# Attention and binary feed-forward on eight cores: V projections into the two score slots, the late Q and K projections from the ramp into rounds 2 to 6

## The chip, the cores and the metric

One Trainium2 chip; the program runs on 8 cores at once, each on its own half of one batch's queries. The metric is the device time of the slowest core in microseconds, median of the runs of a kernel. No core talks to another.

## What is computed

The reference, cut to what matters:

```
xn = layernorm(x)                                # x: 4 x 2048 x 256
q, k, v = xn@Wq+bq, xn@Wk+bk, xn@Wv+bv           # 16 heads of 16
energy = q k^T + bias_table[clip(i - j + 2047, 0, 498)]
att = softmax(energy / (16 * clip(temperature, 0.1, 10))) @ v
h = gelu(xn @ (a1 * sign(w1))^T + b1)            # 1024 wide, a1 = mean |w1| of a row
out = x + (att @ Wp + bp) + h @ (a2 * sign(w2))^T + b2
```

## The kernel before

Two cores share a batch; each takes every second token as its 1024 queries (two chunks of 512, `QCHUNKS`), and all 2048 tokens as keys (four chunks, `CHUNKS`). The attention goes in 32 rounds (`ROUNDS`): 16 heads, two query chunks each.

A round has two halves of work that belong to different heads in time. The first is the softmax maximum: 16 units (`max`), each one matmul of 48 rows on a 512-wide PSUM bank (L506) and one reduction on VectorE (L925; L922 with the bias added, four per head, in the round of the first query chunk). The second comes about a round later: the 16 score tiles of 128 keys by 512 queries, two by two (`exp`): scores (L527, in the first query chunk's last four tiles with bias matmuls, L534), one exponential of two banks on ScalarE (L724), and per four tiles, called a quad here, a PV step (`pv`, eight matmuls of 32 columns, L550). GpSimd splits float32 values into pairs of float16 and adds the parts; SyncE issues all DMAs.

The eight PSUM banks are shared out: 0 to 2 for the maxima (`MAX_BANKS`, in order of "place"), the pairs 3-4 and 5-6 as a ring of two slots for the scores (`RING_BANKS`), 7 for PV. TensorE may issue a maximum only when VectorE has finished the one three places earlier (`max_slot`), and fill a ring slot only when ScalarE has emptied the one two places earlier (`ring_slot`).

The order of the work is a list that every engine walks: `schedule()` gives each step a time in units (two maxima are one unit, `SPAN` = 8 units are a round) and sorts. Engines take the steps that are theirs in this order and wait on semaphores; no engine passes over a step. Before the list stands a prologue: layer norm, transposition, and six projections of heads 0 to 7 (`EARLY`). Of the list matter here:

- `v`, eight steps, each the V projection of 256 tokens: twelve matmuls of 256 columns (L484), one ScalarE copy (L713). Before, at units 0.8, 1.8, ... 7.8, in four banks, 4 to 7, under the semaphores prep_ready and prep_taken.
- `late`, six steps, each the K or Q projection of a 512-token chunk for heads 8 to 15: six matmuls of 512 columns (L462), two ScalarE operations (L695), one on GpSimd (L1098). They use a ring slot. Before, at 9.0, 10.5, ... 16.5. What needs them first is the load of head 8's stack, near unit 110.
- `signs` and `magnitudes`: sign and absolute value of W1 and W2 on ScalarE (L751, L753), sums on GpSimd (L1125). `alpha` at 13.7: matmuls that finish those sums (L578, L580), also in a ring slot. `scales` at 16.1: VectorE works out scales from them (L958 to L969).
- `exp` from 14.5 on, `pv` from 18.2 on (four quads a round, 2 units apart).
- `hidden` and `y`: the feed-forward layer (L589, L590 and L600, L601), in two blocks from unit 68 and 132 on.

The first two places of the ring also wait until all projections that use banks 4 to 7 are taken (`PREP`).

Of the kernel before, what the change touches and what calls it, by code (L numbers as in the profile page):

```python
# [20 lines left out]
BATCH, TOKENS, EMB = 4, 2048, 256  # L21
HEADS = 16
# [10 lines left out]
CHUNKS = TOKENS // CHUNK  # L33
# [34 lines left out]
RING_BANKS = (3, 5)  # L68
# [5 lines left out]
EARLY = [("k", 0), ("q", 0), ("k", 2), ("k", 1), ("k", 3), ("q", 1)]  # L74
# [1 line left out]
FIRST_LOADS = [2 * sum(1 + (EARLY[i][0] == "q") for i in range(len(EARLY)) if FIRST_OF[i] == f) for f in range(3)]  # L76

LATE = [("k", c) for c in range(CHUNKS)] + [("q", c) for c in range(QCHUNKS)]
PREP = len(EARLY) + 2 * CHUNKS

EXP_LAG, TURN_LAG, PV_LAG, SUM_LAG, END_SUM_LAG = 5.5, 2.2, 2.7, 8.2, 4.7

V_AT, V_BY, LATE_AT, LATE_BY = 0.8, 1.0, 9.0, 1.5


def schedule():

    steps = []  # L90
    for u in range(UNITS * ROUNDS):
        steps.append((u / 2, "max", u))
    for h in range(ROUNDS):
        steps.append((SPAN * (h + 1) - 0.4, "peak", h))
        made = SPAN * (h + 1) + EXP_LAG
        for quad in range(QUADS):
            steps.append((made + 2 * (quad + 1) + PV_LAG, "pv", h, quad))
        made += 2 * QUADS + PV_LAG
        steps += [(made + 0.1, "att", h), (made + (SUM_LAG if h < ROUNDS - QCHUNKS else END_SUM_LAG), "sum", h)]
    for i in range(2 * CHUNKS):  # L100
        steps.append((V_AT + V_BY * i, "v", i))
    for n in range(HEADS):

        ready = 12 if n < SLOTS else SPAN * (2 * (n - SLOTS) + 3) + EXP_LAG + 1
        if n > 1:
            steps.append((ready, "stack", n))
        if n:
            steps.append((13 if n == 1 else 2 * SPAN * n - 9 + EXP_LAG - 5.5, "bias", n))
    steps.append((0.2, "split_w", "v"))
    steps += [(-0.5, "signs", 0), (4.5, "signs", 1), (2.5, "magnitudes", 0), (8.2, "magnitudes", 1)]  # L110
    steps.append((SPAN * 2 + 0.1, "scales"))
    special = [(SPAN * (h + 1) + TURN_LAG, "turn", h) for h in range(ROUNDS)]
    special += [(LATE_AT + LATE_BY * i, "late", i) for i in range(len(LATE))]
    special += [(13.7, "alpha")]
    for f in range(QCHUNKS):
        at = SPAN * (9 + 8 * f) + 0.2
        for m in range(HT):
            group, i = divmod(m, HT // 2)
            if m % 2 == 0:
                special.append((at + 2 * SPAN * group - 4 + 0.1 * i, "hidden", f, (m, m + 1)))  # L120
            steps.append((at + 2 * SPAN * group + SPAN * (i // 2) + 0.01 * i, "split", f, m))

        out_at = at + 3 * SPAN + 5 if f == 0 else SPAN * ROUNDS + 1.2
        steps += [(out_at + 1.3 * t, "y", f, t) for t in range(TPC)]
        steps.append((out_at + 1.3 * TPC, "base", f))

    end = SPAN * ROUNDS + EXP_LAG + 2 * QUADS + PV_LAG
    steps += [(end - SPAN + 0.6, "o_turn", 0, 0), (end - SPAN + 1.2, "o_turn", 1, 0)]
    steps += [(end - SPAN + END_SUM_LAG + 2.1, "o_turn", 0, 1)]
    for j in range(2):  # L130
        steps += [(end - SPAN + END_SUM_LAG + 3.2 + 1.5 * j + 0.1 * k, "project", 0, j, k) for k in range(KT)]
    steps += [(SPAN + EXP_LAG + (t + PAIR) / 2, "exp", (t, t + 1)) for t in range(0, TILES * ROUNDS, PAIR)]

    out, ring, maxima = [], 0, 0
    for _, kind, *args in sorted(steps + special, key=lambda s: s[0]):
        if kind in ("exp", "late", "alpha", "hidden"):
            args = [ring] + args
            ring += 1
        elif kind in ("max", "turn", "y", "sum", "o_turn") or kind == "project" and args[-1] == 0:
            args = [maxima] + args  # L140
            maxima += 1
        elif kind == "project":
            args = [maxima - 1] + args
        out.append((kind, args))

    last = QCHUNKS - 1
    out += [("project", [maxima + 1 + j, last, j, 0]) for j in range(2)] + [("o_turn", [maxima, last, 1])]
    out += [("project", [maxima + 1 + j, last, j, 1]) for j in range(2)]
    return out


STEPS = schedule()

EXP_DONE = {t: a[0] + 1 for k, a in STEPS if k == "exp" for t in a[1]}
# [15 lines left out]
def at_least(engine, sem, value):  # L170

    if value > 0:
        engine.wait_ge(sem, value)


def build(nc, x, wq, bq, wk, bk, wv, bv, wp, bp, tab, temperature, w1t, b1, w2t, b2, out):
    with ExitStack() as ctx:
        def sb(name, shape, dt=F32):
            return ctx.enter_context(nc.sbuf_tensor(name, shape, dt))

        def sem(name):
            return ctx.enter_context(nc.semaphore(name))
# [10 lines left out]
        scale = sb("scale", [P, 1])  # L193
# [10 lines left out]
        v_factor = sb("v_factor", [P, 1])  # L204
# [70 lines left out]
        ps = ctx.enter_context(nc.psum_tensor("ps", [P, 8, CHUNK], F32))  # L275
# [15 lines left out]
        prep_ready, prep_taken = sem("prep_ready"), sem("prep_taken")  # L291
# [9 lines left out]
        ring_ready, ring_taken = sem("ring_ready"), sem("ring_taken")  # L301
# [137 lines left out]
        def _(pe):  # L439
# [30 lines left out]
                at_least(pe, prep_taken, i - 3)  # L470
                project_qk(4 + i % 4, what, c, 0).then_inc(prep_ready, 1)

            def values(i):

                c, j = divmod(i, 2)
                item = len(EARLY) + i
                pe.wait_ge(w_split, len(SPLIT_ORDER))
                at_least(pe, prep_taken, item - 3)
                terms = ((w_high, xt_high), (w_high, xt_low), (w_low, xt_high))
                todo = [(k, w, xs) for k in range(KT) for w, xs in terms]  # L480
                for t in range(2):
                    cols = slice((2 * j + t) * P, (2 * j + t + 1) * P)
                    for at, (k, w, xs) in enumerate(todo):
                        last = pe.matmul(ps[:, 4 + item % 4, t * EMB:(t + 1) * EMB], xs[:, c, k, cols], w[:, 2, k, :],  # L484
                                         start=at == 0, stop=at == len(todo) - 1)
                last.then_inc(prep_ready, 1)

            def max_slot(place):

# [20 lines left out]
            def ring_slot(place):  # L510

                if place < 2:
                    pe.wait_ge(prep_taken, PREP)
                at_least(pe, ring_taken, place - 1)
# [124 lines left out]
            for kind, args in STEPS:  # L639
                if kind == "max":  # L640
                    max_unit(*args)
                elif kind == "exp":
                    scores(*args)
                elif kind == "pv":
                    times_v(*args)
                elif kind == "sum":
                    sum_att(*args)
                elif kind == "turn":
                    turn_peak(*args)
                elif kind == "v":  # L650
                    values(*args)
                elif kind == "late":
                    late_qk(*args)
                elif kind == "alpha":
                    alphas(*args)
                elif kind == "hidden":
                    hidden(*args)
                elif kind == "y":
                    ffn_out(*args)
                elif kind == "o_turn":  # L660
                    turn_o(*args)
                elif kind == "project":
                    project_o(*args)

        @block.scalar
        def _(act):
# [38 lines left out]
                act.wait_ge(prep_ready, i + 1)  # L705
                take_qk(i, EARLY[i][0], 0, 4 + i % 4).then_inc(prep_taken, 1)

            def take_v(i):
                item = len(EARLY) + i
                act.wait_ge(v_factor_ok, 1)  # L710
                act.wait_ge(prep_ready, item + 1)
                src = ps[:, 4 + item % 4, :].rearrange("p (t h d) -> p t h d", t=2, h=HEADS)
                act.activation(v_ones[:, 2 * i:2 * i + 2, :, 0:HDIM], src, ACT.Copy,  # L713
                               scale=v_factor[:, 0:1]).then_inc(prep_taken, 1)

            def exponentials(place, tiles):

# [67 lines left out]
            for kind, args in STEPS:  # L785
                if kind == "v":
                    take_v(*args)
                elif kind == "signs":
                    signs(*args)
                elif kind == "exp":  # L790
                    exponentials(*args)
                elif kind == "att":
                    take_att(*args)
                elif kind == "late":
                    take_late(*args)
                elif kind == "alpha":
                    take_alphas(*args)
                elif kind == "hidden":
                    gelus(*args)
# [440 lines left out]
```

## Time and profile before

| | us |
|---|---|
| median of 3 runs | 474.3 (473.88 to 476.5) |
| profiled execution, span of the slowest core (core 4) | 472.9 |
| spans of the eight cores | 468.9 to 472.9 |
| TensorE busy | 434.2 (92%) |
| VectorE busy | 380.7 (80%) |
| ScalarE busy | 352.6 (75%) |
| GpSimd busy | 202.0 (43%) |

The profiled execution is known by its span, from the first to the last instruction of its slowest core; the runs' times were taken apart from it, and their median is 1.4 us above that span. TensorE's busy time counts matmuls that overlap others and the modelled ends of a pipeline, so 92% is not 92% of its peak.

### The profile page before, as it was taken

The page shows a single profiled execution, that of the slowest core. Times are in us where ns is not written, and L with a number is a line of the kernel's source. Part 1 is how long each engine was busy: PE and PEld are TensorE (multiplying, and loading weights), DVE is VectorE, ACT ScalarE, POOL GpSimd, SP SyncE. Part 2 cuts the span into 40 slices and gives each one's busy share as a digit, 9 for nine tenths or more (in the row PEclk, how much of TensorE's full clock was granted, in tenths as well). Part 3 has the DMA queues.
Part 4 walks back from the last instruction along what each step waited for, and adds up shares of the span by engine and source line. Part 5 has one row for each costly group of instructions (what it writes and reads, how often), then busy time and mean ns, then how long its engine had stood idle before and what let it go on. Part 6 is the DMA issues. An engine that isn't in the chain of part 4 may idle for free.

```text
span 472.9 us, 8367 instructions; the slowest of 8 cores (468.9 to 472.9 us)
## 1 busy us (share of the span) xinstructions
PE 434.2 (92%) x2924; PEld 138.6 (29%) x2924; DVE 380.7 (80%) x818; ACT 352.6 (75%) x377; POOL 202.0 (43%) x288
## 2 busy tenths in 40 slices
PE   0387998999999999999999999999999999999996
PEld 0233642222223222253223222222222222223534
DVE  1976868999996987958996978999999999999123
ACT  3466667878788889846788889878878787878480
POOL 8148166222222594846222684852222222223252
PEclk9998998999999999999999999999999999999999
DMA  6913423231314122140313131232231413100002
GB/s 174 271 36 86 73 44 71 78 79 34 90 23 91 24 68 45 35 78 2 91 31 83 23 89 25 36 78 44 70 72 41 90 26 90 23 2 1 2 1 89
DMA packets 26777, 28.51 MB, mean 60 GB/s; under 512 B 5376, under 2 KB 19456, under 8 KB 26736
## 3 DMA queue, kind: packets, MB, share of 16 engines
q1 hardware_dynamic: 26736, 27.99, 26.7%
q8 instruction: 23, 0.38, 0.3%
q14 instruction: 18, 0.15, 0.1%
HBM read 20.36 MB, written 1.20 MB: 46 GB/s over the span
## 4 chain that ended last, share of the span: by engine, by line
PE 53%; DVE 38%; issue 4%; ACT 3%; DMA 2%; SPq 1%; ACTq 0%
DVE peaks L925 32%; PE ps L550 14%; PE ps L506 13%; PE ps L527 6%; PE ps L462 4%; PE ps L534 3%; PE ps L484 3%; PE ps L600 2%; DMA bqk_col<-in_bk 2%; PE ps L620 2%; PE ps L589 2%; PE ps L601 1%; PE ps L590 1%; ACT exps L724 1%; PE ps L560 1%
## 5 line engine op out<-in xcount | busy, mean ns | idle before, releaser
L724 ACT ACTIVATE exps<-ps,exp_scale 128x1024 f32<-128x1024 f32 x256 | 272.4, 1112 | 69.8 <-PE ps L527 47.9
L925 DVE TENSOR_REDUCE peaks<-ps 128x1 f32<-128x512 f32 x448 | 281.9, 680 | 23.1 <-PE ps L506 21.9
L506 PE MATMUL ps<-k_stack,q_stack 48*128 48x512 f16 x512 | 164.9, 386 | 6.6 <-DVE peaks L925 3.2
L527 PE MATMUL ps<-q_stack,k_stack 50*128 50x512 f16 x512 | 147.7, 382 | 2.0 <-ACT q_part L695 0.7
L550 PE MATMUL ps<-exps,v_ones 128*32 128x512 f32 x1024 | 136.4, 605 | 0.0
L1143 POOL TENSOR_SCALAR peak_rest<-peak 128x4 f32<-128x4 f32 x32 | 7.1, 222 | 205.0 <-DVE peak L930 205.0
L506 PEld LDWEIGHTS ps<-k_stack,q_stack 48*128 48x128 f16 x512 | 41.3, 93 | 170.9 <-DVE peaks L925 137.6
L922 DVE CUSTOM_DVE_ANT_0 ps<-ps,bias_max 128x512 f32<-128x512 f32 x64 | 43.5, 702 | 19.5 <-PE ps L506 19.5
L1117 POOL TENSOR_TENSOR early<-early 128x512 f16<-128x512 f32 x32 | 37.1, 1159 | 2.5
L1048 POOL TENSOR_TENSOR early<-early,zero_col 128x512 f16<-128x512 f32 x32 | 33.3, 1039 | 11.4 <-DVE x_in L949 7.7
L527 PEld LDWEIGHTS ps<-q_stack,k_stack 50*128 50x128 f16 x512 | 30.5, 94 | 17.3 <-ACT exps L724 6.3
L550 PEld LDWEIGHTS ps<-exps,v_ones 128*32 128x32 f32 x1024 | 20.1, 108 | 29.8 <-issue 29.8
L731 ACT ACTIVATE early<-ps 128x512 f32<-128x512 f32 x32 | 19.2, 600 | 3.5 <-PE ps L550 3.5
L534 PE MATMUL ps<-bias_exp,flip 128*128 128x128 f16 (+1 forms) x128 | 21.7, 251 | 0.0
L446 PE MATMUL ps<-ident,early 128*128 128x128 f32 x32 | 6.0, 351 | 14.8 <-ACT early L677 14.8
L1153 POOL TENSOR_TENSOR hid_parts<-early,hid_parts 128x512 f16<-128x512 f32 x16 | 18.5, 1155 | 1.3
L1098 POOL TENSOR_TENSOR k_part<-qk_val,k_part 128x512 f16<-128x512 f32 x8 | 9.7, 1217 | 19.2 <-DVE k_part L841 17.4
L1048 POOL TENSOR_TENSOR hid_parts<-early,zero_col 128x512 f16<-128x512 f32 x16 | 16.6, 1039 | 1.3
L1151 POOL TENSOR_TENSOR early<-early,hid_inverse 128x512 f32<-128x512 f32 x16 | 16.6, 1039 | 0.0
L560 PEld LDWEIGHTS ps<-fold,early 128*128 128x128 f16 x256 | 8.5, 96 | 26.1 <-DVE peaks L925 24.3
L600 PE MATMUL ps<-sign,hid_parts 128*128 128x256 bf16 x64 | 14.5, 273 | 0.7 <-issue 0.6
L601 PE MATMUL ps<-sign,hid_parts 128*128 128x256 bf16 x64 | 14.4, 273 | 0.0
(136 smaller groups left out, 389.1 us busy)
## 6 DMA issues: line engine op xcount, KB each, us to landing
bias_max<-bias_dram SPq DMA_DIRECT2D x16, 640.0 KB, 4.7
bias_exp<-bias_dram SPq DMA_DIRECT2D x16, 256.0 KB, 4.2
x_in<-in_x SPq DMA_DIRECT2D x4, 512.0 KB, 9.7
q_stack<-q_part SPq DMA_DIRECT2D x30, 64.0 KB, 2.3
k_stack<-k_part SPq DMA_DIRECT2D x30, 64.0 KB, 2.3
k_stack<-k_part SPq DMA_DIRECT2D x34, 32.0 KB, 2.0
q_stack<-q_part SPq DMA_DIRECT2D x34, 32.0 KB, 2.0
hid_parts<-in_w1t SPq DMA_DIRECT2D x1, 1024.0 KB, 7.0
```

Of the source, the lines that this page charges most:

```text
L506: pe.matmul(ps[:, max_slot(place), :], q_stack[rows, n % SLOTS, queries], k_stack[rows, n % SLOTS, pair * CHUNK:(pair + 1) * CHUNK], start ...
L527: last = pe.matmul(ps[:, bank + b, :], k_stack[rows, n % SLOTS, i * P:(i + 1) * P], q_stack[rows, n % SLOTS, c * CHUNK:(c + 1) * CHUNK], s ...
L534: last = pe.matmul(ps[:, bank + b, 0:width], flip16[:, :], bias_exp[:, n % 2, 2 * half + part, 2 * P - width:2 * P], start=False, stop=par ...
L550: last = pe.matmul(ps[g * VCOLS:(g + 1) * VCOLS, ATT_BANK, :], v_ones[:, key_tile, n, :], exps[:, tile % RING, :], start=quad == 0, stop=q ...
L600: pe.matmul(dst, hid_high[:, m, cols], sign2[:, m, :], start=m == 0, stop=False)
L601: last = pe.matmul(dst, hid_low[:, m, cols], sign2[:, m, :], start=False, stop=m == HT - 1)
L724: act.activation(exps[:, at:at + len(tiles), :], ps[:, bank:bank + len(tiles), :], ACT.Exp, scale=exp_scale[:, 0:1]).then_inc(ring_taken, 1)
L731: act.activation(att, ps[:, ATT_BANK, :], ACT.Copy).then_inc(att_copied, 1)
L922: dve.tensor_tensor_reduce(out=src, in0=src, in1=near, scale=1.0, scalar=-3.0e38, op0=ALU.add, op1=ALU.max, accum_out=into).then_inc(unit_ ...
L925: dve.tensor_reduce(into, src, AX.X, ALU.max).then_inc(unit_done, 1)
L1048: return pool.tensor_tensor(to, what, zero_col[:, 0:1].to_broadcast([P, what.shape[1]]), ALU.add)
L1117: pool.tensor_tensor(att_parts[:, 1, :], att, att_parts[:, 0, :], ALU.subtract).then_inc(att_split, 1)
```

## The change

The V projections are put among the steps that take a ring slot; they are 1.6 units apart (0.8 to 12.0) instead of 1.0. They signal ring_ready and ring_taken, so `PREP` counts the six early projections alone. The late projections start at unit 21 and are 6 units apart (21, 27, 33, 39, 45, 51). No instruction is added or dropped but for waits.

```diff
-PREP = len(EARLY) + 2 * CHUNKS
+PREP = len(EARLY)
...
-V_AT, V_BY, LATE_AT, LATE_BY = 0.8, 1.0, 9.0, 1.5
+V_AT, V_BY, LATE_AT, LATE_BY = 0.8, 1.6, 21.0, 6.0
...
-    for i in range(2 * CHUNKS):
-        steps.append((V_AT + V_BY * i, "v", i))
...
+    special += [(V_AT + V_BY * i, "v", i) for i in range(2 * CHUNKS)]
...
-        if kind in ("exp", "late", "alpha", "hidden"):
+        if kind in ("exp", "late", "alpha", "hidden", "v"):
...
-            def values(i):
+            def values(place, i):
...
-                item = len(EARLY) + i
+                bank = ring_slot(place)
                 pe.wait_ge(w_split, len(SPLIT_ORDER))
-                at_least(pe, prep_taken, item - 3)
...
-                        last = pe.matmul(ps[:, 4 + item % 4, t * EMB:(t + 1) * EMB], xs[:, c, k, cols], w[:, 2, k, :],
+                        last = pe.matmul(ps[:, bank, t * EMB:(t + 1) * EMB], xs[:, c, k, cols], w[:, 2, k, :],
...
-                last.then_inc(prep_ready, 1)
+                last.then_inc(ring_ready, 1)
...
-            def take_v(i):
-                item = len(EARLY) + i
+            def take_v(place, i):
                 act.wait_ge(v_factor_ok, 1)
-                act.wait_ge(prep_ready, item + 1)
-                src = ps[:, 4 + item % 4, :].rearrange("p (t h d) -> p t h d", t=2, h=HEADS)
+                act.wait_ge(ring_ready, place + 1)
+                src = ps[:, RING_BANKS[place % 2], :].rearrange("p (t h d) -> p t h d", t=2, h=HEADS)
                 act.activation(v_ones[:, 2 * i:2 * i + 2, :, 0:HDIM], src, ACT.Copy,
-                               scale=v_factor[:, 0:1]).then_inc(prep_taken, 1)
+                               scale=v_factor[:, 0:1]).then_inc(ring_taken, 1)
```

## Rows read from the trace of the kernel before

**Rows 1.** The page, chain that ended last: share of the span by engine.
```profile
PE 53%; DVE 38%; issue 4%; ACT 3%; DMA 2%; SPq 1%; ACTq 0%
```

**Rows 2.** Windows of three stages: length, busy time (instructions), clock, DMA.
```profile
42.00:58.00 16.00, 15.76 (x113) 10.14 (x113) 10.39 (x22) 9.69 (x11) 4.88 (x5) 0.89 0.35 56
...
69.00:77.00 8.00, 6.16 (x26) 1.82 (x24) 6.03 (x15) 6.14 (x9) 3.64 (x6) 0.79 0.57 116
...
86.00:97.00 11.00, 10.52 (x72) 2.18 (x69) 10.96 (x20) 9.71 (x10) 2.77 (x5) 1.00 0.15 26
```
The busy times are, in order, those of PE, PEld, DVE, ACT and POOL; behind them stand the granted clock, the DMA engines' share and GB/s.

**Rows 3.** Chain of waits in order of time, the ramp: start, length, what.
```profile
44.78 2.20 PE ps L484 x12
...
50.78 1.42 PE ps L484 x12
...
55.99 1.43 PE ps L484 x12
...
61.21 1.40 PE ps L462 x6
...
67.13 1.69 PE ps L580 x16
...
74.12 2.74 PE ps L462 x6
```

**Rows 4.** Timeline of VectorE: start, length, engine, line, operation, tiles.
```profile
69.16 1.89 DVE L925 TENSOR_REDUCE peaks<-ps 128x1 f32<-128x512 f32 x3 [2.38 <-PE ps L506]
...
73.03 0.16 DVE L958 SCALAR_TENSOR_TENSOR hid_bound<-b_col 128x8 f32<-128x8 f32 x1
...
75.19 0.68 DVE L925 TENSOR_REDUCE peaks<-ps 128x1 f32<-128x512 f32 x1
...
90.89 6.84 DVE L925 TENSOR_REDUCE peaks<-ps 128x1 f32<-128x512 f32 x11
```

**Rows 5.** Timeline of ScalarE in the ramp.
```profile
51.14 1.90 ACT L751 ACTIVATE sign<-hid_parts 128x2048 bf16<-128x2048 f32 x1
...
59.76 0.69 ACT L695 ACTIVATE qk_val<-ps,bqk_col 128x512 f32<-128x512 f32 x1 [1.56 <-PE ps L462]
...
69.31 1.28 ACT L724 ACT_TABLE_LOAD   x1
```

**Rows 6.** Timeline of GpSimd in the ramp.
```profile
58.32 4.49 POOL L1125 TENSOR_TENSOR hid_parts<-hid_parts 128x1024 f32<-128x1024 f32 x3
```

**Rows 7.** Timeline of TensorE, from the alphas on.
```profile
68.74 0.39 PE L506 MATMUL ps<-k_stack,q_stack 48*128 48x512 f16 x2
...
77.66 1.06 PE L550 MATMUL ps<-exps,v_ones 128*32 128x512 f32 x8
...
96.98 1.06 PE L550 MATMUL ps<-exps,v_ones 128*32 128x512 f32 x8
...
99.91 1.06 PE L550 MATMUL ps<-exps,v_ones 128*32 128x512 f32 x8
...
102.49 1.07 PE L550 MATMUL ps<-exps,v_ones 128*32 128x512 f32 x8
...
106.38 1.07 PE L550 MATMUL ps<-exps,v_ones 128*32 128x512 f32 x8
...
115.45 0.39 PE L506 MATMUL ps<-k_stack,q_stack 48*128 48x512 f16 x1
115.45 0.60 PE L527 MATMUL ps<-q_stack,k_stack 50*128 50x512 f16 x2
```

**Rows 8.** Timeline of TensorE around one output step of the feed-forward layer.
```profile
212.92 1.06 PE L550 MATMUL ps<-exps,v_ones 128*32 128x512 f32 x8
...
214.88 0.28 PE L600 MATMUL ps<-sign,hid_parts 128*128 128x256 bf16 x1
...
216.74 0.39 PE L506 MATMUL ps<-k_stack,q_stack 48*128 48x512 f16 x1
...
217.27 1.06 PE L550 MATMUL ps<-exps,v_ones 128*32 128x512 f32 x8
```

## The prediction

> **What bounds the kernel now.** I read the page's chain first [rows 1]: TensorE holds 53% of the path and VectorE 38%, ScalarE 3%. So the two trade the path between them, and a microsecond taken from one counts only where that one ends last. Next the windows by stage [rows 2]. From 42 to 58 us (the first round's maxima with the eight V projections) TensorE is busy 15.76 of 16 us and VectorE 10.39: TensorE bounds. From 69 to 77, where the first exponentials start, nobody is full and the granted clock is 0.79. From 86 to 97, a round in which no score tile needs the bias, VectorE is busy 10.96 of 11 and bounds. The second half of the rounds is otherwise: in each pair of rounds one quad (four score tiles, four maxima and one PV step) also has eight bias matmuls, and takes 3.89 us from PV to PV (102.49 to 106.38) [rows 7], with TensorE never idle.
>
> A plain quad is four reductions of 0.62 us (6.84 us for 11) [rows 4], 2.49 us. TensorE needs less: a maximum and the first score tile start at the same instant (115.45, two rows) [rows 7], since they use different halves of the rows, so four such pairs are 4 x 0.22 and the PV step 1.0: 1.9 us, 0.6 under VectorE. From a maximum's issue to the start of its reduction pass 0.42 us (68.74 to 69.16) [rows 4, 7]. The three banks of maxima hold 3 x 0.62 = 1.86 us of VectorE work, so TensorE can be away for about 1.4 us when they are full, and no longer.
>
> **The ramp, part one: to the alphas.** The change keeps the eight V projections but spreads them over 12 units of schedule time instead of 8, and takes four "late" projections away from between units 9 and 15. Each of those is six matmuls, 1.40 us at 61.21 [rows 3]; a V is twelve shorter ones, 1.42 (50.78), and its period with two maxima is 1.74 ((55.99 - 50.78)/3) [rows 3]. On paper 4 x 1.40 = 5.6 us of TensorE's time go. Not all of it comes back, because VectorE is late next: 2.4 to 3.6 maxima now lie between two V's, and three of them cost VectorE 1.86 us against TensorE's 1.42 + 0.43 = 1.85. I walked it place by place. The first V does not move (it waits for the split of Wv). The second starts behind one maximum more, at about 45.05 instead of 44.7, at the low clock, where it takes 2.2 (44.78) [rows 3] less what the returning clock saves: done at 47.05. From there each maximum waits for the reduction three places before it, each reduction for its maximum plus 0.42, each V for the slot two places before. The remaining V's start at 48.4, 50.3, 52.65, 55.05, 57.75 and 60.5. VectorE is starved by 0.2 to 0.8 us around five of them, 2.5 us in all. ScalarE's sign and magnitude passes over W2 (two of 1.9 us) [rows 5] stand between the third and fourth V there; with two slots instead of four, the sixth V must wait for the fourth to be taken, at about 55.0, which costs 0.4 (in the 55.05 above). The alphas start at 62.35 and take 2.2 (1.69 and the two matmuls ahead of it) [rows 3], so the next maximum is issued at 64.56; before it was 68.74 [rows 7]. That is 4.2 us earlier. The alphas also wait for GpSimd's sum over W2, 4.49 us behind the first peak [rows 6]. That peak comes at about 55.2, so the sum ends near 60.6, in time by 1.7; without that margin the alphas would start up to as much later.
>
> **The ramp, part two: the first exponentials.** Before, 68.74 to the first PV at 77.66 [rows 7] is 8.9 us. In it lie the table load, 1.28 us [rows 5], the late projections of the two query chunks, the second of them at 74.12 taking 2.74 us at the low clock [rows 3], and VectorE's scales of the hidden layer, 2.2 us (73.03 to 75.19) [rows 4]. After, no projection is left there. VectorE has places 29 to 33 (5 x 0.62), a peak, the scales 2.2 and place 34; TensorE then issues place 37 and the PV step: 64.99 + 3.1 + 0.2 + 2.2 + 0.6 = 71.1. So the first PV is at 71.2, 6.4 us earlier than before (gain of this part: 2.2). Ends: 8.2 if VectorE is never starved in the ramp; 4.6 if each V there starves it by 0.3 more than my walk has.
>
> **The clock.** From 65 to 71 TensorE then has little to do, as it had ahead of 74.12, where the granted clock fell and the 69 to 77 window reads 0.79 [rows 2]. The level is 1.2 GHz instead of 2.4 there. Likely it falls again, now with the first PV step (1.0 us doubled) and a few pairs in it: I charge 0.7, between 0 and 1.5 (the 1.3 us that 74.12 lost against 61.21).
>
> **The six projections in the rounds.** They stand at units 21, 27, ... 51, each halfway between two PV steps. Per projection TensorE does the same 1.40 us, ScalarE two activations of 0.69 (59.76) [rows 5], and GpSimd one subtraction. The first lies in a bias quad, where TensorE is never idle: 1.4 in full. For the others I walk again: the banks are not full after a PV step (1.0 of 1.86 is gone, two pairs return 0.8), so the projection starves VectorE by 0.5 to 0.65, and the PV step two maxima later by another 0.35 to 0.45, after which TensorE catches up. That is 1.0 each. The nearest row is an FFN output step: 1.86 us of TensorE (214.88 to 216.74) in a quad of 4.35 (212.92 to 217.27) [rows 8], which without it takes 2.93 (96.98 to 99.91) [rows 7]: 1.42 for 1.86, so 0.44 was hidden, and 1.40 - 0.44 = 0.96. Sum 1.4 + 5 x 1.0 = 6.4. Ends: 3.9 if half a microsecond of each of the five is all that shows (the 0.6 that a plain quad has spare, and some of the banks), 8.4 if nothing is hidden.
>
> What queues behind them: on ScalarE the next exponential, 1.3 us late, but the PV that wants it is placed 2.7 units (3.3 us) after it; on GpSimd the split of a peak or of an attention tile, 1.2 us late once (unit 39.6), with over 2 us until its turn. The SP queue loses nothing: the stacks of heads 8 to 15 are wanted near unit 110. These I cost at nothing; bare, each would be at most its own 1.2 to 1.3 us.
>
> **Sum.** -6.4 + 0.7 + 6.4 = +0.7 us on the span of 472.9, so 473.6. The median of the runs is 1.4 above that span, so 475.0. This is no change: 0.5% (2.4 us) is about what a measurement of this kernel can tell. The work left the ramp and is paid again in the rounds, where there is as little room.
>
> **Rivals.**
> Faster: the rounds swallow the projections. For it: VectorE bounds from 86 to 97 and TensorE has 0.6 us spare per plain quad, with five projections 6 units apart, so each has three quads in which to refill. Against: what is lost is lost at once, by the 1.86 us of the banks, and refilling costs no time but gives none back; the FFN step hid only 0.44. At 3.9 for the six and 7.0 for the ramp: -7.0 + 0.7 + 3.9 = -2.4, 471.9; with the ramp at its end 470.7. 17%.
>
> Slower: ScalarE and the two ring slots. A projection takes a slot for two activations, 1.3 us, and the score tiles two places on wait for it; TensorE waits in order, so the maxima behind them wait too. If that wait exceeds the slack, a projection costs 1.7 instead of 1.0 to 1.4: 6 x 1.7 = 10.2, so +4.5, 478.8. It decides from the point where ScalarE ends a projection more than about 1.3 us after TensorE ends it, that is when an exponential was still running at that time. For: ScalarE has two exponentials and the projection in one quad. Against: by my walk the slot is free as TensorE comes to it. 13%.
>
> Slower too: the clock falls inside the thinner ramp. The trace shows the low clock after TensorE had waited for the split of Wv (the 2.20 us of 44.78, against 1.42 at full clock) [rows 3], and again at 74.12. If it falls once more between 50 and 62, three or four V's take 0.8 more each, +2.4 to 3.2: 477.8. The Trainium skill (TensorE: Matmul & The Clock Gate, section on a second failure mode by cycling PSUM banks) tells of a kernel in which short waits between groups of matmuls made the clock swing; by that rule this rival would win. The trace speaks against it between 58 and 69, where maxima and projections with short waits between them ran at full clock (61.21 took 1.40). 8%.
>
> **How the numbers follow.** The forecast has 62%; of it 61 lie within 0.5% and 1 above. Faster by over 0.5% is the first rival, 0.17; slower is the two others and that 1, 0.22. The range goes from 471.9, the faster rival (about half of its 17% lies below), to 478.3, just under the ring rival, of which, with a part of the clock rival, some 11% lie above.
>
> **What would show it.** In the changed profile the first V starts at 42.2 still; the maximum behind the alphas near 64.6; the first PV near 71.2 (if later than 73, the clock or the scales); six groups of six projection matmuls inside quads of 3.4 to 3.6 us, one of 5.3; the PV steps from round 7 on shifted by about +0.7 against before, and the tail alike. I am wrong if a projection's quad is under 3.1 us (faster rival), if score tiles wait for ScalarE's projection (ring rival), or if a V from 48 on takes over 2 us (clock rival).

## The result, and the profile after

The changed kernel takes 476.94 us (median of 4 runs, 476.57 to 477.63) against 474.41 for the kernel before (4 runs), a ratio of 1.0049 with a 95% interval of 1.0026 to 1.0071: about half a per cent longer, and the interval leaves out "no change". The profiled execution spans 475.2 us on its slowest core (core 5), before 472.9 (core 4).

The chain of the changed kernel has moved a little further to TensorE, against [rows 1]:

```profile
PE 55%; DVE 36%; issue 4%; ACT 3%; DMA 1%; SPq 1%; ACTq 0%; DVEq 0%
```

The windows by stage, to hold against [rows 2] (busy times of PE, PEld, DVE, ACT and POOL, then granted clock, DMA share, GB/s):

```profile
42.00:58.00 16.00, 14.13 (x93) 8.16 (x94) 11.80 (x24) 8.44 (x9) 6.53 (x7) 0.89 0.32 64
58.00:65.00 7.00, 6.43 (x50) 4.63 (x49) 5.52 (x10) 1.37 (x2) 2.74 (x3) 1.00 0.19 37
65.00:77.00 12.00, 10.70 (x44) 2.12 (x44) 9.53 (x24) 7.98 (x9) 4.89 (x5) 0.58 0.42 108
86.00:97.00 11.00, 10.74 (x78) 2.81 (x76) 9.86 (x20) 9.71 (x11) 3.63 (x6) 1.00 0.08 15
```

Three things stand in them. The V projections do what was forecast: VectorE is busy 11.80 us of the first 16 instead of 10.39, and TensorE no longer fills the window. Then, from 65 to 77, the granted clock is 0.58: TensorE is near its 1.2 GHz level for most of twelve microseconds, where before 69 to 77 read 0.79. And from 86 to 97, where VectorE used to be busy 10.96 of 11 us, it is busy 9.86: a projection there starves it.

The chain in order of time, against [rows 3], shows the same in single steps. The first two of these rows are the second and the eighth V projection, then come the alphas, the first two PV steps, and the first two late projections:

```profile
44.98 2.12 PE ps L482 x12
...
60.95 1.42 PE ps L482 x12
...
63.53 1.68 PE ps L578 x16
...
71.34 1.86 PE ps L548 x8
...
75.22 1.86 PE ps L548 x8
...
78.50 1.40 PE ps L461 x6
...
88.39 1.40 PE ps L461 x6
```

A PV step of eight matmuls is 0.99 us on the chain at full clock. Both of the first two take 1.86.

TensorE's timeline gives the milestones of [rows 7]: the maximum behind the alphas, and PV steps 0, 1, 2 and 19.

```profile
65.14 0.39 PE L504 MATMUL ps<-k_stack,q_stack 48*128 48x512 f16 x2
...
71.28 1.94 PE L548 MATMUL ps<-exps,v_ones 128*32 128x512 f32 x8
...
75.16 1.94 PE L548 MATMUL ps<-exps,v_ones 128*32 128x512 f32 x8
...
81.44 1.06 PE L548 MATMUL ps<-exps,v_ones 128*32 128x512 f32 x8
...
133.66 1.07 PE L548 MATMUL ps<-exps,v_ones 128*32 128x512 f32 x8
```

The PV steps mark time in both kernels alike, and the first V projection starts at nearly the same time in both traces (42.10 and 42.18), so the starts of the same step can be subtracted all the way down. That is the ledger of the change:

| PV step | before, us | after, us | shift | what lies ahead of it |
|---|---|---|---|---|
| 0 | 77.66 | 71.28 | -6.4 | the ramp, without projections |
| 1 | 80.38 | 75.16 | -5.2 | low clock |
| 2 | 84.28 | 81.44 | -2.8 | low clock, first projection, in the bias quad |
| 5 | 91.93 | 90.25 | -1.7 | second projection |
| 8 | 99.91 | 99.17 | -0.7 | third |
| 11 | 108.87 | 109.06 | +0.2 | fourth |
| 14 | 116.93 | 117.99 | +1.1 | fifth |
| 17 | 125.00 | 127.21 | +2.2 | sixth |
| 19 | 131.38 | 133.66 | +2.3 | nothing; from here to the end it stays 2.2 to 2.3 |

Outside these steps the quads have the lengths of before within 0.1 us (the quads right behind a projection took up to 0.13 more or less). What the change is worth is all there: 6.4 us gained up to the first PV step, 8.7 given back behind it.

### The profile page after: what moved, and what is told of

Read it like the earlier page. It is cut to its first block, busy times and chain, and to the rows that moved or that the text cites. A ratio compares the mean times of both kernels' runs of the same rounds, so it can differ in the third digit from the quotient of the medians.

```text
span 475.2 us, 8367 instructions; the slowest of 8 cores (472.3 to 475.2 us)
## 1 busy us (share of the span) xinstructions
PE 435.9 (92%) x2924; PEld 138.6 (29%) x2924; DVE 380.2 (80%) x818; ACT 352.1 (74%) x377; POOL 201.7 (42%) x288
## 4 chain that ended last, share of the span: by engine, by line
PE 55%; DVE 36%; issue 4%; ACT 3%; DMA 1%; SPq 1%; ACTq 0%; DVEq 0%
DVE peaks L922 30%; PE ps L548 15%; PE ps L504 14%; PE ps L525 7%; PE ps L461 4%; PE ps L532 3%; PE ps L482 2%; PE ps L598 2%; PE ps L618 2%; PE ps L587 2%; PE ps L599 1%; PE ps L588 1%; DMA bqk_col<-in_bk 1%; PE ps L558 1%; ACT exps L721 1%
## 5 line engine op out<-in xcount | busy, mean ns | idle before, releaser
L504 PE MATMUL ps<-k_stack,q_stack 48*128 48x512 f16 x512 | 167.2, 390 | 8.1 <-DVE peaks L922 4.7
L525 PE MATMUL ps<-q_stack,k_stack 50*128 50x512 f16 x512 | 149.2, 386 | 1.2 <-ACT exps L721 0.4
L548 PE MATMUL ps<-exps,v_ones 128*32 128x512 f32 x1024 | 138.1, 612 | 0.0
```

Of the source, the lines that this page charges most:

```text
L504: pe.matmul(ps[:, max_slot(place), :], q_stack[rows, n % SLOTS, queries], k_stack[rows, n % SLOTS, pair * CHUNK:(pair + 1) * CHUNK], start ...
L525: last = pe.matmul(ps[:, bank + b, :], k_stack[rows, n % SLOTS, i * P:(i + 1) * P], q_stack[rows, n % SLOTS, c * CHUNK:(c + 1) * CHUNK], s ...
L548: last = pe.matmul(ps[g * VCOLS:(g + 1) * VCOLS, ATT_BANK, :], v_ones[:, key_tile, n, :], exps[:, tile % RING, :], start=quad == 0, stop=q ...
```

## What I wanted to know

First theory: the last five projections cost 5.1 us together (-2.8 to +2.3), 1.0 each, as forecast. What was forecast too low is the clock: 0.7 us. Between PV 0 and PV 2 the changed kernel takes 10.16 us, before 6.62; of the 3.5 between them a projection should explain 1.4 and the clock the other 2.1. The rival is that ScalarE's two ring slots, not the clock, hold that stretch. The trace of the changed kernel speaks against it by itself: from PV 0 to PV 2 TensorE is busy in all of the 10.16 us, so it never waits for a slot there, and the granted clock is 0.71.

```profile
71.28:81.44 10.16, 10.16 (x48) 2.56 (x47) 6.30 (x14) 4.71 (x6) 3.26 (x3) 0.71 0.18 65
```

The second question is why a projection costs 1.0 in a round, which is how the gain was lost: VectorE starved because TensorE is away too long, or the slot.

All ratios below are to the kernel before, run on the same chip beside it, with 95% intervals. The changed kernel's own is 1.0049.

## Experiments on the ramp and the clock

**Fill TensorE's waits.** Eleven matmuls whose results nobody reads go to the PV bank ahead of its first use.

```diff
+    steps += [(15.1, "warm", 2), (16.05, "warm", 3), (16.55, "warm", 1), (17.6, "warm", 5)]
...
+            def warm(n):
+                for _ in range(n):
+                    pe.matmul(ps[:, ATT_BANK, :], w_high[:, 0, 0, 0:P], xt_high[:, 0, 0, :], start=True, stop=True)
```

> The changed kernel with 11 extra matmuls of 512 columns (0.22 us each at full clock), results unused, on TensorE where it waits between 65 and 71 us. Theory (the low clock from 67 to 77 us costs 2.2 us): the clock stays up or falls for less, PV 0 to PV 1 takes 2.7 to 2.9 us instead of 3.88, PV 2 comes at 79.3 to 80.0 instead of 81.4, the time is 1.5 to 2.2 us under that of the changed kernel. Rival (the 2.2 us are waits of ScalarE's ring, the clock only goes with them): PV 2 not earlier, time the same or up to 1 us longer by the added matmuls.

Measured: 1.0069 (1.0054 to 1.0085). TensorE's timeline, the added matmuls on L490 and PV steps 0 to 2:

```profile
66.54 0.60 PE L490 MATMUL ps<-xt_high,w_high 128*128 128x512 f16 x2
...
72.03 2.32 PE L490 MATMUL ps<-xt_high,w_high 128*128 128x512 f16 x5
...
74.64 1.06 PE L554 MATMUL ps<-exps,v_ones 128*32 128x512 f32 x8
...
77.16 1.07 PE L554 MATMUL ps<-exps,v_ones 128*32 128x512 f32 x8
...
82.56 1.07 PE L554 MATMUL ps<-exps,v_ones 128*32 128x512 f32 x8
```

The time did not fall, and the half of the theory that filling holds the clock up is wrong. The clock fell in spite of the fill, and the five matmuls at 72.03 took 2.32 us, 0.43 apiece, so the maximum behind the alphas (65.78 here) lies 8.9 us ahead of the first PV step instead of 6.1. But the clock was back for the PV steps, and so the run prices it: PV 0 to PV 2 takes 7.92 us, with the same projection between them, the same ring slots and the same ScalarE work. Against 10.16 that is 2.2 us for the low clock, and against the 6.62 of before 1.3 for the first projection. The ring rival falls for this stretch. (What is queued ahead of PV 0 is not quite equal, since the fill let ScalarE finish; some tenths of the 2.2 may be that.) Quad by quad: from PV 1 to PV 2, the bias quad, it is 3.90 us before, 6.28 in the changed kernel and 5.40 here, so the first projection costs 1.5 in its own quad and the clock 0.9; from PV 0 to PV 1 it is 2.72, 3.88 and 2.52, so the clock costs another 1.2 to 1.4.

The rows above are of the slowest core, and the fill did not act alike on all. From the maximum behind the alphas to PV 2 the changed kernel takes 15.7 to 16.5 us on its eight cores. With the fill six cores take 15.0, and two, the slowest among them, 16.5 and 16.8, because the clock stays low there for longer. In each of the six executions at least two cores have a lower mean clock than the rest (0.989 or less, against 0.993 or more), and the time is that of the slowest core. So the fill did gain on most cores, and the metric did not see it.

**The parts alone.** First the late projections without the V part:

```diff
-V_AT, V_BY, LATE_AT, LATE_BY = 0.8, 1.0, 9.0, 1.5
+V_AT, V_BY, LATE_AT, LATE_BY = 0.8, 1.0, 21.0, 6.0
```

> The kernel before, with the late projections alone moved to units 21 to 51; the V projections stay in four banks, 1.0 apart. Theory (spreading the V projections is what lets VectorE reduce beside them): VectorE still has 14 reductions to do when the last V is done, the maximum behind the alphas is issued near 67.1 instead of 65.1 and the time is 1.5 to 2.5 us above the changed kernel, near 479. Rival (the two ring slots cost the V projections more than the spread gives): 474 to 476.5, at or under the changed kernel.

Measured: 1.0124 (1.0104 to 1.0143), 480.33 us. The direction is the theory's, the size is more than it said. The windows tell why:

```profile
65.00:71.00 6.00, 6.00 (x26) 4.50 (x26) 2.20 (x5) 1.33 (x3) 0.00 (x0) 0.50 0.49 107
71.00:77.00 6.00, 5.20 (x21) 1.06 (x21) 5.79 (x17) 4.65 (x5) 2.81 (x4) 0.50 0.38 114
```

The V projections pack TensorE early, and once they are through it has only maxima to issue, at VectorE's pace, for some 7 us. The clock is 0.50 through both windows and the alphas take twice their time there (3.41 us for 1.84). From the first V projection to the first PV step it is 32.2 us, against 29.2 in the changed kernel (the starts themselves, 75.90 and 71.28, differ by 1.5 more, as this core's first V projection comes later).

Then the V part without the late one (changed kernel, `LATE_AT, LATE_BY = 9.0, 1.5`):

> The changed kernel with the late projections back at units 9.0 to 16.5, so that only the V projections' slots and spacing differ from before. Theory: TensorE's work in the ramp is that of before, the time is that of before within 1 us, at most 1.5 us longer because V and late projections now share two slots; the clock dips near 74 us for about 3 us as before. Rival (the V part costs time by itself): 2 us or more over before.

Measured: 0.9997 (0.9979 to 1.0014). As the theory had it. So the V part alone changes nothing, the late part alone costs 1.2%, and both together cost 0.5%: by the ratios the V part is worth 3.6 us when the projections leave the ramp, and nothing while they fill it.

**VectorE's scales.** The changed kernel with the scales moved into the bias quad:

```diff
-    steps.append((SPAN * 2 + 0.1, "scales"))
+    steps.append((21.2, "scales"))
```

> The changed kernel with VectorE's scales of the hidden layer (1.3 to 2.2 us) moved from unit 16.1 to 21.2, into the quad in which VectorE waits 3.5 us for TensorE. Theory (ScalarE's table load and four exponentials end at 71.1 us, so the first PV cannot come before 71.2; the clock falls as well): the time is 0 to 1 us lower. Rival (the scales are what holds the ramp): the first PV comes near 70 us and the time falls by 1.5 us or more.

Measured: 1.0024 (1.0009 to 1.004); 475.92 us, some 1.2 us under the changed kernel by the ratios, whose intervals overlap. PV steps 0 to 2:

```profile
70.74 1.93 PE L548 MATMUL ps<-exps,v_ones 128*32 128x512 f32 x8
...
74.40 1.06 PE L548 MATMUL ps<-exps,v_ones 128*32 128x512 f32 x8
...
79.80 1.06 PE L548 MATMUL ps<-exps,v_ones 128*32 128x512 f32 x8
```

Read as they stand, the starts of the first PV step (70.74 and 71.28) look like the theory's. They are not: this core is 0.6 us later than the other up to the last V projection (61.47 and 60.88). From that mark PV 0 comes 9.3 us on instead of 10.4, 1.1 us earlier, on all eight cores. The first line below is the maximum ahead of PV 0 in the changed kernel, which waits for VectorE; that wait is gone with the scales. The second is ScalarE with the scales moved: its four exponentials end at 71.73, a microsecond after PV 0 has started, so they do not hold it.

```profile
70.74 0.61 PE L504 MATMUL ps<-k_stack,q_stack 48*128 48x512 f16 x1 [0.80 <-DVE peaks L922]
```

```profile
67.60 4.13 ACT L721 ACTIVATE exps<-ps,exp_scale 128x1024 f32<-128x1024 f32 x4
```

So the theory's step was wrong and the rival's right: VectorE's scales held the first PV step, though the time fell by 1.2 us and not by the 1.5 or more that the rival named. A second gain came behind it, where neither had looked: PV 0 to PV 2 takes 9.06 us instead of 10.16, with the clock back by PV 1, and PV 1 to PV 2 takes 5.40 us, as in the kernel with the fill, against 6.28 in the changed one. The same move with the late projections left in the ramp, as before:

```diff
-    steps.append((SPAN * 2 + 0.1, "scales"))
+    steps.append((21.2, "scales"))
...
-V_AT, V_BY, LATE_AT, LATE_BY = 0.8, 1.6, 21.0, 6.0
+V_AT, V_BY, LATE_AT, LATE_BY = 0.8, 1.6, 9.0, 1.5
```

> The V projections in ring slots 1.6 apart, the late projections left in the ramp (9.0 to 16.5), the scales at 21.2 in the bias quad. Theory: the V part alone is worth nothing (0.9997), the moved scales took 1.2 us off the changed kernel; here they take 0.5 to 1.3 us off before, ratio 0.997 to 0.999. Rival (in the ramp with its projections VectorE's scales lie beside ScalarE's and TensorE's work anyway): 0.999 to 1.001.

Measured: 1.0012 (0.9994 to 1.003). The rival holds: from the last V projection to the first PV step it is 13.0 us, as with the V part alone, so the scales do not hold that step while the projections lie beside them.

**The alphas.** On top of the moved scales:

```diff
-    special += [(13.7, "alpha")]
+    special += [(17.6, "alpha")]
```

> The changed kernel with the scales at unit 21.2 and the alphas' matmuls (2.2 us of TensorE, most of them one column wide) from unit 13.7 to 17.6, behind the fourth pair of score tiles, where TensorE waits for ScalarE. Theory (TensorE's order holds the ramp): the table load starts near 63 us, the first PV comes at 69.9 instead of 70.7, and the time is 0.8 to 1.4 us under the kernel with the scales alone moved, ratio near 1.000. Theory of the clock: it falls after the alphas and the waits around them; with the alphas later it falls later, and for one stretch of about 3.4 us instead of two or three. Rival (the alphas now block the first PV): PV 0 at 71.5 or later, ratio 1.003 or more.

Measured: 1.0131 (1.0107 to 1.0155). A miss, and a plain one. ScalarE first, then TensorE:

```profile
63.48 1.28 ACT L721 ACT_TABLE_LOAD   x1
```

```profile
70.14 3.41 PE L578 MATMUL ps<-all_ones,hid_parts 128*128 128x1 f32 x16
...
74.02 1.93 PE L548 MATMUL ps<-exps,v_ones 128*32 128x512 f32 x8
```

The table load did move up: it starts 2.3 us after the last V projection instead of 4.8. But the clock fell, with only maxima and score tiles on TensorE since the last V, before the alphas came, and these took 3.41 us instead of 1.84, with the first PV step behind them in the queue. It also clears the alphas of a suspicion: the clock does not need them to fall.

## Experiments on the price of a projection in a round

**Halves.** Each late projection in two of 256 columns, twelve steps from 23.0, 6 units apart; ScalarE's two operations and GpSimd's one are half as wide.

```diff
-LATE = [("k", c) for c in range(CHUNKS)] + [("q", c) for c in range(QCHUNKS)]
+LATE = [("k", c, s) for c in range(CHUNKS) for s in range(2)] + [("q", c, s) for c in range(QCHUNKS) for s in range(2)]
...
+                    last = pe.matmul(ps[:, bank, 0:CHUNK // 2], w[:, which, k, P:2 * P], xs[:, c, k, cut],
+                                     start=at == 0, stop=at == len(todo) - 1)
```

> The changed kernel with each late projection cut in two of 256 columns: twelve steps of 0.65 us on TensorE and two half-wide operations on ScalarE each, 6 units apart from 23.0. Theory (a projection costs 1.0 us because 1.4 us in one piece is longer than the banks of maxima can bridge, while the rounds have 0.6 us to spare per quad): a half costs 0.1 to 0.3 us, the twelve 1.2 to 3.6 together instead of 6.6, and the time falls 3 to 5 us under the changed kernel, ratio 0.994 to 0.998. Rival (in a round every microsecond of TensorE's work shows, whatever its pieces): a half costs 0.5 to 0.7, the time is that of the changed kernel or more.

Measured: 1.0126 (1.0109 to 1.0143). My theory fell: a half costs most of what a whole one does, so two of them cost more than one whole. From PV step 5 to PV step 6 the shift against before goes from -3.61 to -2.76, 0.85 us for 0.65 us of matmuls, and the other steps in plain quads cost 0.6 to 0.9. TensorE behind such a half, and ScalarE at that time:

```profile
90.41 0.27 PE L574 MATMUL ps<-xt_high,w_low 128*128 128x256 f16 x1
90.62 0.39 PE L504 MATMUL ps<-k_stack,q_stack 48*128 48x512 f16 x1
91.13 0.39 PE L525 MATMUL ps<-q_stack,k_stack 50*128 50x512 f16 x2
```

```profile
89.96 1.11 ACT L727 ACTIVATE exps<-ps,exp_scale 128x1024 f32<-128x1024 f32 x1 [0.42 <-PE ps L525]
90.97 0.47 ACT L745 ACTIVATE qk_val<-ps,bqk_col 128x256 f32<-128x256 f32 x1
```

The half is done by 90.6 and a maximum follows. The score tiles behind it could have started with that maximum, as they do elsewhere; they start at 91.13, when the exponential that runs until 91.07 has freed its slot. Without the projection that slot would have been wanted one unit (1.24 us) later. Behind the whole projection of the changed kernel (88.32) the score tiles do start with the maximum, at 89.72. That points to a price of a step in the ring that does not shrink with its length, of up to 0.5 us here. The banks of maxima have a part in it too; VectorE behind this half:

```profile
93.08 1.89 DVE L933 TENSOR_REDUCE peaks<-ps 128x1 f32<-128x512 f32 x3 [0.62 <-PE ps L504]
```

**Ahead of the PV step instead of halfway.** First the halves (24.1, 30.1, ...):

```diff
-V_AT, V_BY, LATE_AT, LATE_BY = 0.8, 1.6, 23.0, 6.0
+V_AT, V_BY, LATE_AT, LATE_BY = 0.8, 1.6, 24.1, 6.0
```

> The twelve half projections, each put directly ahead of a PV step (24.1, 30.1, ...) instead of between two PV steps. Theory from the profile of the halves (the score tiles one unit behind a projection wait for the slot of the exponential two ring places before; that wait makes a step in the ring cost 0.83 us whatever its length): ahead of a PV step the PV's own 1.0 us covers that wait, a half costs 0.3 to 0.5, the time falls 4 to 6 us under the kernel with the halves at 23.0, ratio to before 1.000 to 1.004. Rival (it is the number of steps and their drain on TensorE): 0.8 per half again, ratio 1.012.

Then the whole ones, the changed kernel with `LATE_AT = 24.1`:

> The changed kernel with its six whole projections directly ahead of PV steps (24.1, 30.1, ...). Theory of the banks (1.4 us plus the PV's 1.0 is longer than three reductions can bridge): a projection costs 1.0 to 1.3, the time is that of the changed kernel within 1 us, ratio 1.003 to 1.007. Rival (the ring wait is what a whole projection costs too): 0.4 to 0.6 each, 3 us less, ratio 0.998 to 1.000.

Measured: 1.0168 (1.0146 to 1.019) and 1.0133 (1.0112 to 1.0154). Both theories of the slot fell as I had put them, and of the banks' one only the direction held: a half now costs 0.8 to 1.1 us instead of the 0.3 to 0.5 of the theory, and a whole projection 1.4 to 1.7. TensorE around one, and VectorE:

```profile
91.58 0.39 PE L461 MATMUL ps<-xt_high,w_high 128*128 128x512 f16 x1 [0.25 <-ACT exps L721]
...
92.98 0.64 PE L548 MATMUL ps<-exps,v_ones 128*32 128x512 f32 x4
```

```profile
87.73 4.95 DVE L922 TENSOR_REDUCE peaks<-ps 128x1 f32<-128x512 f32 x8
94.40 1.89 DVE L922 TENSOR_REDUCE peaks<-ps 128x1 f32<-128x512 f32 x3 [1.72 <-PE ps L504]
```

Here the projection itself waits for the slot, 0.25 us, because the score tiles ahead of it have only just been issued; then 1.4 us of it and the PV step's 1.0 stand in one piece, and VectorE, with three banks full, runs dry for 1.72 us. Halfway between two PV steps it runs dry twice for less. VectorE in the changed kernel, around the second projection:

```profile
90.14 1.29 DVE L922 TENSOR_REDUCE peaks<-ps 128x1 f32<-128x512 f32 x2 [0.81 <-PE ps L504]
91.68 4.37 DVE L922 TENSOR_REDUCE peaks<-ps 128x1 f32<-128x512 f32 x7 [0.25 <-PE ps L504]
```

0.81 + 0.25 = 1.06 us, and that quad is 3.73 long instead of 2.57. So for a whole projection the rows show the banks of maxima setting the price. For a half, slot and banks both stand in the rows (ahead of a PV step a half waits 0.25 us for the slot, and VectorE runs dry for 1.09 behind it), and how the price divides between them is not shown, since the run that was to separate them missed. What the runs do show, in both places, is that two halves cost more than one whole. The place of the change, halfway, is the better of the two tried.

## Combinations

The scales at 21.2 and the late projections from 27.0, past the bias quad:

> The changed kernel with the scales at unit 21.2 and the late projections from 27.0 on, so that none lies in a quad with bias matmuls before unit 50. Theory (a projection costs 1.4 to 1.5 us in a bias quad and 1.0 in a plain one): 0.4 to 0.6 us under the kernel with the scales alone moved, ratio to before near 1.001. Rival (the quad of the scales was where the first projection was hidden, and is now empty): the same as that kernel, 1.0024, or more.

Measured: 1.0019 (1.0004 to 1.0034), against 1.0024 for the moved scales alone: the size fits, but the intervals overlap almost wholly, so it shows nothing. Scales at 21.2, alphas at 17.6 and the halves from 23.0 together:

> The three moves together: scales at 21.2, alphas at 17.6, the late projections in twelve halves from 23.0. If the effects add: the sum of what the three gained, ratio 0.990 to 0.995. If the gain of one was the slack that another used, it is no better than the best of them alone.

Measured: 1.0189 (1.0173 to 1.0204); two of the three were losses, and they nearly add (1.1% for the alphas over the kernel with the moved scales, 0.8% for the halves over the changed kernel). Last, each piece where it had been cheapest:

```diff
+V_AT, V_BY, LATE_TIMES = 0.8, 1.3, (11.2, 12.6, 29.0, 33.0, 39.0, 45.0)
...
-    steps.append((SPAN * 2 + 0.1, "scales"))
+    steps.append((21.2, "scales"))
```

> V projections 1.3 apart in ring slots, two late projections in the ramp (11.2, 12.6), four halfway between PV steps in plain quads (29, 33, 39, 45), the scales at 21.2: the cheapest place that the runs so far show for each. Theory (a projection costs about 1.4 us in the ramp less what TensorE waits there, 1.0 in a plain quad, 1.5 in a bias quad; the clock is low for one or two stretches of 3.4 us): 0 to 1.5 us under the kernel before, ratio 0.997 to 1.000. Rival (each piece is worth what it costs wherever it stands): 1.000 to 1.003, no version of this kind beats before.

Measured: 0.9995 (0.998 to 1.001). It takes back what the change lost and no more. No version tried beats the kernel before.

## The prediction, point by point

The forecast was 475.0 us, no change; 476.94 came, inside the range of 471.9 to 478.3. The ratio of 1.0049 lies on the bound between the forecast's case and "slower", and its interval leaves out the "no change" that was forecast. The sum was +0.7 us against the profiled span and +2.3 was measured. One term makes the difference.

- **The ramp up to the alphas** was 0.6 us too good: the maximum behind them was forecast for 64.56 and came at 65.14. The V projections from the third on were forecast to start at 48.4, 50.3, 52.65, 55.05, 57.75 and 60.5; the trace has them at 48.60, 50.55, 52.87, 55.24, 57.98 and 60.88. The walk was 0.2 us short from the third on and 0.4 at the last; its waits are the real ones, and the sixth V projection does wait for ScalarE to take the fourth (0.35 us).
- **The first exponentials**: forecast 71.2 for the first PV step, 71.28 measured. The span from the alphas was 6.1 us instead of the forecast 6.6. That VectorE's scales hold this step was right, as the run with the scales moved shows, but their length was taken over from before: 2.2 us from first to last there, 1.2 after (68.77 to 70.00). One operation makes the difference. Before, VectorE's second scale operation and GpSimd's subtraction of the last query projection lie beside each other and end together (74.31 and 74.29):

```profile
73.22 1.09 DVE L960 SCALAR_TENSOR_TENSOR hid_bound<-alpha,hid_bound 128x8 f32<-128x8 f32 x1
```

```profile
73.14 1.15 POOL L1098 TENSOR_TENSOR q_part<-qk_val,q_part 128x512 f16<-128x512 f32 x1 [3.90 <-ACT q_part L695]
```

After, the subtraction is gone from there, and the same operation takes 0.17:

```profile
68.95 0.17 DVE L957 SCALAR_TENSOR_TENSOR hid_bound<-alpha,hid_bound 128x8 f32<-128x8 f32 x1
```

It is 1.09 or 1.10 on all eight cores of the two kernels in which the two meet (before, and the V part alone), and 0.17 in the profiles in which they do not. So the change shortened the scales as well, which the prediction did not count. That the late start and the shorter scales nearly cancelled in the first PV step is luck.
- **The clock** is the step that failed. I had charged 0.7 us, between 0 and 1.5; it was 2.0 to 2.2, outside these ends. I took the fall before 74.12 as the pattern (one projection at the low clock), and counted the first PV step and a few pairs. The low stretch was much longer: it began near 67 and held until 77, over two PV steps, which cost 0.9 us more each, and into the bias quad.
- **The six projections**: forecast 1.4 + 5 x 1.0 = 6.4, measured 1.5 + 5.1 = 6.6, each in its own quad (over both quads from PV 0 to PV 2 the first is 1.3, and the sum 6.4). The row of the FFN output step gave 0.96 for a plain quad, near the measured 1.0. The reason given, the banks of maxima, holds for whole projections (VectorE waits 0.81 + 0.25 in one of them). A wait for a slot of the ring was in the rival alone, and with the wrong condition, the end of ScalarE's work on the projection; where the rows show such a wait (91.13 and 91.58 above), it is for the end of an exponential before it.
- **The rivals.** The faster one, that the rounds swallow the projections, is out: each costs 0.9 to 1.2 us. The ring rival did not decide this kernel. The clock rival was the right mechanism in the wrong place. From 58 to 65 the clock is 1.00, with V projections and waits of 0.6 us between them; the fall came in the stage of the first exponentials. By the rule of the Trainium skill (TensorE: Matmul & The Clock Gate, section on a second failure mode by cycling PSUM banks) short waits between groups make the clock swing. The trace agrees only in part: in the stage from 65 to 77 the waits are no longer than 0.80 us and the clock does fall, but once and not in swings; it also fell with most of the waits filled, and from 58 to 65, with waits of the same kind between the V projections, it did not fall.

## What to carry to other kernels

Work that is moved out of a stage where one engine is full is paid again where it lands, unless that engine has slack there in one piece: here 0.6 us were free in each quad, the piece was 1.4, and 1.0 of it showed. Cutting work into halves can cost more than it hides; look for what the next user of the slot, and of the banks, waits for. A stage that is thinned out on TensorE should be costed at the low clock as well, with the work that comes behind it, and not only at the length it had in the denser schedule. And a length taken over from an old trace can hold time that it owed to work that the change moves away.

## What the runs showed of the hardware

The eight cores run the same program, and their clocks do not fall alike. In the profiled execution of the kernel before, two cores of the same chip from 69 to 80 us, core 0 first, then core 4, the slowest:

```profile
69.00:80.00 11.00, 9.53 (x58) 2.79 (x58) 10.23 (x26) 8.99 (x11) 7.18 (x7) 1.00 0.27 87
...
69.00:80.00 11.00, 9.16 (x45) 2.48 (x41) 8.69 (x21) 9.14 (x12) 6.56 (x8) 0.84 0.41 85
```

Four of the eight cores stayed at full clock there and four did not. From the first V projection to PV step 2 took 39.1 to 40.6 us on the four that did, 42.1 to 42.2 on the others. In the changed kernel all eight fell (0.57 to 0.65 from 65 to 77), and the same stretch took 37.2 to 39.5. As the time is that of the slowest core, a fall that half of the cores escape is paid in full anyway; but two traces of one kernel can differ by some 1.5 us here although the program is the same, and a step should be compared between traces only from a common mark, as the PV steps above. The starts of the first V projection also differ by up to 2.4 us between the cores of one run (40.51 to 42.92). The first projection of the prologue already starts 22.96 to 25.37 us into the span; the cause is open.

Which work stands in the stage goes with how often the clock falls there. With all six late projections in the ramp it fell on four of eight cores in the kernel before, on one in the V part alone, and on none in that kernel with the scales moved. In the changed kernel, and in nine others with some or all of them moved out, it fell on all eight.

Filling TensorE's waits with dense matmuls of 512 columns did not keep the clock up in that stage. It came back earlier by it, which gained about 1 us on six cores and nothing on the slowest. What exactly lets it fall is left open: it fell with the alphas ahead of the stage and without them, and with most of the waits filled.
